# Reordered three-slot MLP, a later register load, and leftover columns turned by one transpose

## The edit

Five things change together. The register load of the expert moves from the first layer to a place behind the products of the values, and loads one number, from which the other is computed in registers. The first layer transposes the second token tile earlier and has two more idle products. `mlp` writes the last 64 inner columns a second time beside the first, so that `turn_h` turns the leftover block with one transpose, as it does the others. The last part of the tanh and its first multiply now work in the buffer `sm`. The order of the MLP's calls changes on all engines, with other PSUM banks for slot 2, its down product and the scatter. At the end, the first tile's many-expert part is added before the scatter instead of after it, and the last down products follow the scatter.

```diff
-        h = sb("h", [P, NT, INNER])
+        h = sb("h", [P, NT, INNER + HALF])
...
         def turned_bank(u, j):
-            return (SC(1, 0), G(0), SC(0, 0))[j] if u == LAST else (H(u), SC(u, 0), SC(u, 1))[j]
+            return (G(1), G(0), SC(0, 0))[j] if u == LAST else (H(u), SC(u, 0), SC(u, 1))[j]
...
         def down_bank(u):
-            return G(1) if u == LAST else H(u)
+            return SC(0, 1) if u == LAST else H(u)
 
         def scatter_bank(t):
-            return SC(t, 1)
+            return SC(1, t)
...
+        def gated_part(u, j):
+
+            return h_part(u, j) if j < len(PARTS) - 1 else sm[:, u % NT, u // NT, 0:PARTS[j]]
...
             tanh_part(0, 0)
             squares_x3(1)
+            tanh_part(0, 1)
+            mlp_high(1)
+            tanh_part(0, 2)
+            split_chunk(12)
+            split_chunk(13)
+            tanh_part(1, 0)
             scatter_out()
             split_h(0, 0)
-            tanh_part(0, 1)
-            mlp_high(1)
-            split_chunk(12)
-            tanh_part(0, 2)
             split_h(0, 1)
-            tanh_part(1, 0)
+            tanh_part(1, 1)
             mlp_high(2)
-            split_chunk(11)
-            tanh_part(1, 1)
             split_h(0, 2)
             tanh_part(1, 2)
-            split_chunk(13)
+            split_chunk(11)
             tanh_part(2, 0)
             split_h(1, 0)
+            split_h(1, 1)
+            tanh_part(2, 1)
             split_chunk(14)
-            tanh_part(2, 1)
-            split_h(1, 1)
-            tanh_part(2, 2)
             split_h(1, 2)
             split_h(2, 0)
+            tanh_part(2, 2)
...
             def mlp(t, j):
-                x, width, bank = h_part(t, j), PARTS[j], ps[:, part_bank(t, j), :]
+                x, width, bank = gated_part(t, j), PARTS[j], ps[:, part_bank(t, j), :]
                 dve.wait_ge(th_r, part_count(t, j))
                 dve.scalar_tensor_tensor(out=x, in0=x, scalar=1.0, in1=bank[:, 0:width],
                                          op0=ALU.add, op1=ALU.mult).then_inc(tg_r, 1)
                 dve.wait_ge(tg_r, part_count(t, j))
-                dve.tensor_tensor(x, x, bank[:, width:2 * width], ALU.mult).then_inc(h_r, 1)
+                if j == len(PARTS) - 1:
+                    dve.tensor_tensor(h_cols(t, INNER, HALF), x[:, width - HALF:], bank[:, 2 * width - HALF:2 * width], ALU.mult)
+                dve.tensor_tensor(h_part(t, j), x, bank[:, width:2 * width], ALU.mult).then_inc(h_r, 1)
...
             def add_few(t):
                 dve.wait_ge(scattered, t + 1)
-                dve.tensor_tensor(res[:, t, 0:D], ps[:, scatter_bank(t), 0:D], res[:, t, 0:D], ALU.add).then_inc(x3_few, 1)
-
-            def result(t):
-                dve.wait_ge(x3_few, t + 1)
+                add = dve.tensor_tensor(y[:, t, :] if t == 0 else res[:, t, 0:D], ps[:, scatter_bank(t), 0:D], res[:, t, 0:D], ALU.add)
+                add.then_inc(y_r if t == 0 else x3_few, 1)
+
+            def add_many(t):
                 dve.wait_ge(out_factor_r, t + 1)
                 dve.wait_ge(down_mm, (1, 3)[t])
-                weighted_sum(y[:, t, :], ps[:, down_bank(t), 0:D], out_factor[:, t:t + 1], res[:, t, 0:D]).then_inc(y_r, 1)
+                if t == 0:
+                    weighted_sum(res[:, t, 0:D], ps[:, down_bank(t), 0:D], out_factor[:, t:t + 1], res[:, t, 0:D]).then_inc(x3_many, 1)
+                    dve.wait_ge(x3_many, 1)
+                else:
+                    dve.wait_ge(x3_few, 1)
+                    weighted_sum(y[:, t, :], ps[:, down_bank(t), 0:D], out_factor[:, t:t + 1], res[:, t, 0:D]).then_inc(y_r, 1)
...
+            split_left_lo()
+            mlp(2, 2)
             h_low(2, 1)
             h_low(2, 2)
+            add_many(0)
             few_low()
             add_few(0)
-            result(0)
             add_few(1)
-            result(1)
+            add_many(1)
...
             def expert_offsets():
 
                 pe.wait_ge(expert_at_r, 1)
-                return tuple(pe.value_load(expert_at[0:1, e:e + 1], min_val=0, max_val=EXPERT) for e in range(E))
+                at = pe.value_load(expert_at[:, :], min_val=0, max_val=EXPERT)
+                return at, EXPERT - at
...
                 for n in blocks_of(j):
                     at = (n - 2 * j) * P
-                    if n < FULL:
-                        last = pe.transpose(ps[:, turned_bank(u, j), at:at + P], h_cols(u, n * P, P), ident[:, :])
-                        continue
-                    for r in (slice(0, HALF), slice(HALF, P)):
-                        last = mm(ps[r, turned_bank(u, j), at:at + P], h_cols(u, INNER - HALF, HALF), ident[:, :])
+                    cols = h_cols(u, n * P if n < FULL else INNER - HALF, P)
+                    last = pe.transpose(ps[:, turned_bank(u, j), at:at + P], cols, ident[:, :])
...
             x_tok(0)
+            x_tok(1)
...
             few_count()
+            warm_start()
...
             trig_product()
-            x_tok(1)
             few_places()
-            at_many, at_few = expert_offsets()
+            warm_gate()
             gate_bias(1)
...
             qkv_values(0)
+            at_many, at_few = expert_offsets()
...
             gate_up(0, 1)
-            turn_h(0, 0)
-            scatter_t()
             mlp_input_t(1)
             gate_up(0, 2)
             gate_up(1, 0)
+            turn_h(0, 0)
+            scatter_t()
             turn_h(0, 1)
+            gate_up(1, 1)
             few_input_t()
-            gate_up(1, 1)
             turn_h(0, 2)
             gate_up(1, 2)
             gate_up(2, 0)
             turn_h(1, 0)
+            turn_h(1, 1)
             bank_read(0, 1)
             gate_up(2, 1)
-            turn_h(1, 1)
+            turn_h(1, 2)
             bank_read(0, 2)
+            turn_h(2, 0)
             gate_up(2, 2)
-            turn_h(1, 2)
-            down_units(0, range(FULL))
+            down_units(0, range(0, 3))
+            turn_h(2, 1)
+            down_units(0, range(3, FULL))
             down_left(0)
-            bank_read(1, 1)
-            turn_h(2, 0)
-            turn_h(2, 1)
             turn_h(2, 2)
             down_units(2, range(FULL))
             down_left(2)
-            down_units(1, range(FULL))
+            down_units(1, range(0, 4))
             few_scattered(0)
             few_scattered(1)
+            down_units(1, range(4, FULL))
             down_left(1)
```

More of the change, by code:

```diff
@@ L127, in build_program @@
         few_is1, few, many_half = sb("few_is1", [P, 1]), sb("few", [P, NT]), sb("many_half", [P, NT])
-        few_rank, expert_at = sb("few_rank", [P, NT]), sb("expert_at", [1, E], I32)
+        few_rank, expert_at = sb("few_rank", [P, NT]), sb("expert_at", [1, 1], I32)
         gather, scatter = sb("gather", [P, NT, P]), ctx_hi[:, 1]
@@ L260, in build_program @@
         mask_set, is1, pick_v, picks = (sem(n) for n in "mask_set is1 pick_v picks".split())
[L261 to L264, removed]
+        before_set, few_mm, few_is1_r, few_r, expert_at_r, rank_mm, rank_r, many_r, gather_r = (
+            sem(n) for n in "before_set few_mm few_is1_r few_r expert_at_r rank_mm rank_r many_r gather_r".split())
+        turned_few_mm, scatter_r, few_norm_r, few_factor_r, few_hi_r, few_lo_r, scattered, x3_few, x3_many = (
+            sem(n) for n in "turned_few_mm scatter_r few_norm_r few_factor_r few_hi_r few_lo_r scattered x3_few x3_many".split())
         ck_mm, ck_r, cv_r = sem("ck_mm"), sem("ck_r"), sem("cv_r")
@@ L502, in tanh_part @@
                     act.wait_ge(few_norm_r, 1)
-                act.activation(h_part(u, j), ps[:, part_bank(u, j), 0:PARTS[j]], ACT.Tanh,
+                act.activation(gated_part(u, j), ps[:, part_bank(u, j), 0:PARTS[j]], ACT.Tanh,
                                scale=norm_half[:, u:u + 1] if u < LAST else few_norm[:, :]).then_inc(th_r, 1)
@@ L893, in _ @@
             mlp(0, 0)
+            mlp(0, 1)
             mlp_low(1)
+            mlp(0, 2)
+            mlp(1, 0)
             h_low(0, 0)
-            mlp(0, 1)
-            mlp(0, 2)
             h_low(0, 1)
-            mlp(1, 0)
+            mlp(1, 1)
             mlp_low(2)
-            mlp(1, 1)
             h_low(0, 2)
@@ L905, in _ @@
             h_low(1, 0)
-            split_left_lo()
+            h_low(1, 1)
             mlp(2, 1)
-            h_low(1, 1)
-            mlp(2, 2)
             h_low(1, 2)
             h_low(2, 0)
+            split_left_lo()
+            mlp(2, 2)
             h_low(2, 1)
             h_low(2, 2)
+            add_many(0)
             few_low()
             add_few(0)
-            result(0)
             add_few(1)
-            result(1)
+            add_many(1)
         @block.gpsimd
@@ L951, in places @@
             def places():
-                pool.iota(place[:, :], pattern=[[1, P]], base=0, channel_multiplier=0).then_inc(place_set, 1)
```

(9 more changed lines are left out.)

## The program it belongs to

```python
memory_proj = memory @ W_mem.T
context = softmax(x @ memory_proj.T / sqrt(256)) @ memory_proj
gate = sigmoid(concat([x, context]) @ W_gate.T + b_gate)
x = rmsnorm(x + gate * context)
...
vm = (tt[:, :-1] == 1) & (tt[:, 1:] == 1)            # last position False
q, k, v = split(where(vm, n1(x) @ v_qkv, n1(x) @ l_qkv))
x = x + where(vm, ctx @ v_dense, ctx @ l_dense)       # ctx: causal attention, 16 heads
x = x + cross_attention(n2(x), encoder) @ cdense_w
mi = n3(x)                                            # [tokens, 256]
v_out = silu(mi @ v_gate) * (mi @ v_up) @ v_down      # inner width 688
l_out = silu(mi @ l_gate) * (mi @ l_up) @ l_down
x = x + where(vm, v_out, l_out)
```

## Where the time went without the edit

| | |
|---|---|
| measured, median of 3 runs | 86.19 us (86.06 to 86.37) |
| the profiled execution's own time | 85.31 us |
| its span on the slowest core (core 6) | 83.4 us |
| spans of cores 0 to 7 | 81.3, 81.7, 80.5, 81.5, 81.8, 81.3, 83.4, 82.3 us |
| mean granted TensorE clock, core 6 | 0.980 (others 0.992 to 1.000) |
| busy on core 6: TensorE, ScalarE, VectorE, GpSimd | 90%, 60%, 56%, 41% |
| chain that ended last, by engine | TensorE 72%, ScalarE 11%, VectorE 7%, GpSimd 4%, issue 3% |

### Its profile

One profiled execution on the slowest core, in us unless ns is written; L12 is line 12 of the kernel. 1 busy time (PEld: TensorE's weight loads), 2 busy tenths in 40 slices (PEclk: granted clock), 3 DMA queues, 4 the chain that ended last, 5 costly groups with the idle time before them and its releaser, 6 DMA issues.

```text
span 83.4 us, 1754 instructions; the slowest of 8 cores (80.5 to 83.4 us)
## 1 busy us (share of the span) xinstructions
PE 75.2 (90%) x628; PEld 61.2 (73%) x628; DVE 46.4 (56%) x132; ACT 50.1 (60%) x123; POOL 34.1 (41%) x45
## 2 busy tenths in 40 slices
PE   3999999699999989999996999989989999999930
PEld 3998876566897966888982778767759788879920
DVE  2004886967569896434677162345097658923280
ACT  6034646247599967968999858384756858331200
POOL 3900016002382391000952999979456593000000
PEclk9999999957999999999999999999999999999999
DMA  1899998449920005000000029875000000000003
GB/s 22 253 158 295 324 328 282 190 79 382 402 88 4 4 0 150 31 0 0 0 0 8 0 53 214 291 196 171 10 0 0 0 0 0 8 0 0 0 1 124
DMA packets 3321, 8.48 MB, mean 102 GB/s; under 512 B 369, under 2 KB 882, under 8 KB 3314
## 3 DMA queue, kind: packets, MB, share of 16 engines
q1 hardware_dynamic: 3314, 8.38, 33.1%
HBM read 8.12 MB, written 0.26 MB: 101 GB/s over the span
## 4 chain that ended last, share of the span: by engine, by line
PE 72%; ACT 11%; DVE 7%; POOL 4%; issue 3%; ACTq 0%
PE ps L1044 60%; PE ps L1285 5%; ACT w_hi L333 3%; POOL w_lo L926 2%; ACT ckblk L333 2%; DVE top L765 2%; PE ps L1419 2%; PE ps L1186 2%; ACT t_hi L333 1%; POOL rms L930 1%; ACT h_hi L333 1%; DVE h_lo L638 1%; ACT ctx_hi L333 1%; DVE kblk L760 1%; ACT sm L461 1%
## 5 line engine op out<-in xcount | busy, mean ns | idle before, releaser
L926 POOL TENSOR_TENSOR w_lo<-stage,w_hi 128x1024 fp32r<-128x1024 f32 (+2 forms) x9 | 18.9, 2105 | 11.9 <-ACT w_hi L333 11.9
L1044 PE MATMUL ps<-w_lo 128*128 128x256 f32 x31 | 8.7, 404 | 1.4 <-DVE w_lo L644 1.4
L333 ACT ACTIVATE w_hi<-stage 128x1024 fp32r<-128x1024 f32 (+2 forms) x10 | 9.1, 917 | 0.0
L1044 PEld LDWEIGHTS ps<-w_lo 128*128 128x128 f32 x31 | 6.3, 264 | 2.2 <-DVE w_lo L644 1.4
L1044 PE MATMUL ps<-w_hi,t_hi 128*128 x18 | 7.4, 413 | 0.2 <-ACT t_hi L333 0.2
L930 POOL TENSOR_TENSOR rms<-mean_sq,minus_half 128x1 f32<-128x1 f32 x6 | 3.4, 560 | 9.2 <-ACT sm L348 6.3
L765 DVE TENSOR_REDUCE top<-ps 128x8 fp32r<-128x512 f32 x8 | 5.2, 686 | 3.2 <-PE ps L1044 3.2
L1044 PE MATMUL ps<-w_lo,t_hi 128*128 x18 | 6.7, 370 | 0.0
L1044 PE MATMUL ps<-qkv_hi,t_hi 128*128 128x512 f32 (+1 forms) x16 | 6.6, 412 | 0.0
L1044 PE MATMUL ps<-qkv_lo,t_hi 128*128 128x512 f32 (+1 forms) x16 | 5.5, 344 | 0.0
L333 ACT ACTIVATE sm<-ps 128x512 f32<-128x512 f32 x8 | 4.7, 600 | 1.4 <-PE ps L1285 1.4
(11 more groups left out here) (211 smaller groups left out, 194.1 us busy)
## 6 DMA issues: line engine op xcount, KB each, us to landing
stage<-in_w_gu SPq DMA_DIRECT2D x4, 512.0 KB, 5.3
stage<-in_w_qkv SPq DMA_DIRECT2D x4, 384.0 KB, 7.7
stage<-in_w_down SPq DMA_DIRECT2D x2, 512.0 KB, 5.0
stage<-in_w_gu SPq DMA_DIRECT2D x2, 352.0 KB, 3.7
stage<-in_w_dense SPq DMA_DIRECT2D x1, 512.0 KB, 9.9
xw<-in_xw SPq DMA_DIRECT2D x1, 384.0 KB, 3.1
w_late<-in_w_late SPq DMA_DIRECT2D x1, 384.0 KB, 4.2
gxf<-in_gxf SPq DMA_DIRECT2D x1, 314.0 KB, 5.2
```

The source lines that it names most:

```text
L333: return act.activation(out_, in_, ACT.Copy, scale=scale)
L926: pool.tensor_tensor(lo, raw(n), f32(hi), ALU.subtract).then_inc(w_lo_r[n % RING], 1)
L1044: return pe.matmul(o, lhs, rhs, start=start, stop=stop, skip_group_check=True)
```

## A guess before measuring

The prediction took TensorE to bound the kernel in the last stage, from 53.8 us on. 86.19 us less 2.1 us (turning, waits, tail) and 0.6 us (register load) gave 83.5 us, range 82.2 to 84.9 us.

## On the chip

The kernel now needs 4.1% less time.

The kernel after takes 82.75 us (median of 4 runs, 82.55 to 83.18) against 86.16 us before (86.06 to 86.37) in the same comparison: a ratio of 0.959, with a 95% interval of 0.955 to 0.963. The kernel became 3.4 us faster. In every recorded execution of after in this comparison, some cores ran at a lower clock than the rest.

What follows compares the result with a forecast made beforehand.

Steps and rivals of the forecast that it cites:

- Turning the leftover block: Last stage, TensorE: one transpose in place of two products saves 0.23 us, three times, 0.7 us in all.
- the additional multiply: Last stage, VectorE: the added multiply of 64 columns falls to VectorE, which has slack.
- Waits between the calls: Last stage, TensorE: waits of 0.32, 0.18 and 0.35 us should close with the third slot's turns between products; counted 0.7 us.
- The end: Tail after TensorE's last product: the end comes about 0.65 us past it instead of 1.36 us, giving 0.7 us.
- The hole at the register load: Core 6's TensorE standstill, 14.84 to 15.61 us, and the lower clock then go; 0.6 of 1.1 us taken.
- The idle products: Around the register load's old place: with the load behind twelve queued products, they should remove the standstill; 0.6 us together.
- The strongest way to the other side: Last stage: ScalarE's new order idles TensorE about 0.8 us, the clock falls, some 3 us lost: 87.1 us; slower 0.04.

## Review

### Why the prediction was right, and which steps missed

The forecast was 83.5 us within 82.2 to 84.9 us, faster with a chance of 0.93; measured were 82.75 us, 3.4 us less than before where 2.7 us were forecast. "Full clock" below is said of cores with a mean granted clock of 0.989 or more, and the stage is TensorE's time from the first gate and up product to the last down product. What made the kernel faster is two things of different kinds. On all cores TensorE's last stage and the end behind it are about 3 us shorter: cores at full clock span 78.7 us in the median against 81.6 us. On the slowest core, a hole of 0.8 us in TensorE's work at the register load and the clock that fell behind it are gone: with the load alone changed (one number, behind the values' products) the kernel took 84.01 us against 85.90 us. Together that would be about 4.8 us, and one execution of after without any slowed core took 81.53 us. A granted clock of 0.81 on some cores in the last stage gave about 1.2 us of it back in the median (82.75 - 81.53, one execution). That the total came near the forecast is in part luck: two terms were 2.1 us too small together, and a loss of 1.2 us was not in the sum.

- **Turning the leftover block: right, 0.7 us forecast.** The new turning alone made the kernel 0.8 us faster (85.04 against 85.88 us), and putting the old one back into the kernel after made cores at full clock 0.9 us slower. The prediction took 0.23 us a block; from transpose to next product it was 0.57 us before and 0.16 us after, 0.41 us a block. Its remark that the additional multiply costs nothing, as VectorE has slack, missed in one place: the last turn waited for VectorE and came 0.25 us late, which it did not with the old turning. Three times 0.41 less 0.25 is 0.98 us, and the stage took 23.54 us with the old turning and 22.57 us with the new one.
- **Waits between the calls: right in kind, half the size.** The prediction added up listed idle times (0.32, 0.18 and 0.35 us) and counted 0.7 us. The new order alone is worth 1.5 us on a core at full clock (80.1 against 81.6 us, and 23.5 against 25.0 us for the stage). The listed idle is only what is left when a wait outlasts the products still running: the two parts around the waits of 0.18 and 0.35 us took 3.41 us before and 2.58 us after, 0.83 us less for 0.53 us listed. Most of the rest lies where the third slot's three turns stood in one block, 1.40 us with their wait; spread between other products, by the order alone, they took 0.90 us.
- **The end: right, 0.7 us forecast.** In the trace VectorE's last sum ended 1.36 us past the last product before and 0.57 us after, and with the old end put back cores at full clock were 0.6 us slower.
- **The hole at the register load: right in kind, a third of the size.** The prediction took the gap of 1.1 us between core 6 and the next core, and about half of it, as one of eight cores showed the fallen clock. But the time is that of the slowest core, and 25 of the 28 recorded executions of before have at least one such core (mean clock 0.97 to 0.98). These span 83.7 us in the median (83.2 to 84.1) against 81.6 us, so that one or two in eight are enough to be paid nearly every time. The load's change alone won 1.9 us.
- **The cause of the hole was missing.** It was put down to the register loads. They wait for an offset that GpSimd writes: an operation on one number, which in the trace before took 1.03 us on core 6 and 0.21 us on core 3. It was slow exactly where VectorE had just started a split of 0.96 us. Making VectorE wait for that write, and nothing else, made the kernel 1.8 us faster (84.22 against 86.03 us). The idle products, which the prediction credited beside the load, were not needed: with the load alone moved behind the values' products, and one number loaded in place of two, the hole was gone while the slow write was still there on two of eight cores. Whether the place or the single number does it, no run takes apart.
- **The strongest way to the other side did not come.** The two weight splits ahead of the second slot's first tanh left no idle time: TensorE's list of waits after has none in the last stage past 53.1 us, and the clock did not fall to 0.50 there on any core.
- **A cost that the prediction did not have.** 11 of the 12 recorded executions of after hold cores at a mean clock of 0.94 to 0.95, which span 80.6 us against 78.7 us. Before, such cores hardly count, since they span 83.8 us and the cores with the hole are as long (83.7 us). The two losses were hidden behind each other, and removing one laid the other bare.

### What to carry to other kernels

A fault that strikes one core in a few at random is paid in full and nearly always when the slowest core counts: look at every core of the trace, and price it by the span of the cores that have it against the rest, not by its frequency. Where an in-order engine reads a value that another engine writes late, put the read behind queued work, and see whether the late write is itself held up. An idle time listed between products can be less than what a better order gives, here 0.53 us against 0.83; compare the start-to-start length of the whole stretch with that of products that run without waits.

### What the runs showed of the hardware

- **VectorE holds GpSimd.** In the profiled executions of before, of the new turning alone and of the new order alone, 24 cores, the GpSimd write of one number took 0.99 to 1.03 us on five cores, where it started within 0.05 us after a VectorE subtraction of two SBUF operands, and 0.21 us on the other 19. On core 6 before it ended 0.08 us after that subtraction: 12.66 + 1.03 = 13.69 us against 12.65 + 0.96 = 13.61 us. The same five cores, and no others, have the hole in TensorE's work. The Trainium skill says the same (SBUF — State Buffer, "SBUF: two separate sides"): a VectorE operation with two SBUF inputs that starts first takes a port pair shared with GpSimd for its whole length, and a GpSimd operation that reads SBUF waits. With this, the traces agree in all 24 cores.
- **The clock can fall after a hole of 0.8 us, and need not.** Core 6 before stood at 0.50, the 1.2 GHz level, from 17 to 19 us, after TensorE had worked 0.04 of 0.80 us and then on small products. Core 0 of the same execution had a hole of 0.81 us and stayed at 1.00. Of the five cores with the hole four fell (0.50 to 0.59 from 17 to 19 us). What tells them apart is open.
- **A clock of 0.81 in the last stage.** In the windows of the kernel after, core 0:

```profile
60.00:64.00 4.00, 4.00 (x26) 3.79 (x25) 2.54 (x9) 1.58 (x6) 2.08 (x2) 0.81 0.00 0
64.00:68.00 4.00, 4.00 (x21) 3.39 (x20) 2.47 (x8) 2.70 (x7) 2.62 (x2) 0.81 0.00 0
```

  TensorE was busy all the time and got 0.81 of full speed; core 6 of the same execution had 1.00 there. It costs a core 1.9 us (80.6 against 78.7 us). Executions with cores at a mean clock of 0.95 or less were 11 of 12 with the kernel after, 7 of 10 with its two versions that lack one part, 11 of 28 with the kernel before, and 6 of 28 with the versions of before that have one part (or one wait) more. That a denser last stage brings it on is what these counts suggest, but no run isolates it: with the new order alone it was 1 of 4, and for the kernel before it went from 8 of 13 to 1 of 7 between two comparisons. The Trainium skill (TensorE: Matmul & The Clock Gate, "Part 1: The HAM clock gate") describes a peak-current limiter that takes a whole die to 13/16 of the clock. The level agrees with the 0.81 here. The extent only partly: in the profiled execution it was all four cores of a die, but in another, by the mean clocks (0.948), it was cores 2 and 3 alone.
